# Later loads held until the first scores, and seven more warm-up products, in an eight-core transformer and state-space block

**Trace summary.** One profiled execution on the slowest core, in us unless ns is written; L12 is line 12 of the kernel. 1 busy time (PEld: TensorE's weight loads), 2 busy tenths in 40 slices (PEclk: granted clock), 3 DMA queues, 4 the chain that ended last, 5 costly groups with the idle time before them and its releaser, 6 DMA issues. The chain is left out here.

```text
span 262.8 us, 3364 instructions; the slowest of 8 cores (253.9 to 262.8 us)
## 1 busy us (share of the span) xinstructions
PE 207.6 (79%) x1146; PEld 114.8 (44%) x1146; DVE 189.5 (72%) x261; ACT 158.9 (60%) x290; POOL 140.3 (53%) x120
## 2 busy tenths in 40 slices
PE   6795499999999999956996889636962968298582
PEld 6551143121286697842562456102720533164361
DVE  4139955869775572899948999789499985974422
ACT  3265466999647935885659746974156296710292
POOL 3058515800045003069997999999569987600100
PEclk9589959999999999995899599985899597779998
DMA  5999300000000001828400000000000000001001
GB/s 145 287 298 263 92 4 0 2 0 1 2 0 4 0 2 44 280 105 238 185 0 1 0 1 2 0 0 0 0 2 0 0 1 0 0 2 41 0 2 40
DMA packets 9575, 13.46 MB, mean 51 GB/s; under 512 B 2772, under 2 KB 7188, under 8 KB 9556
## 3 DMA queue, kind: packets, MB, share of 16 engines
q1 hardware_dynamic: 9556, 13.21, 16.6%
HBM read 12.62 MB, written 0.59 MB: 50 GB/s over the span
## 5 line engine op out<-in xcount | busy, mean ns | idle before, releaser
L451 POOL TENSOR_TENSOR arena<-qk,arena 128x1020 f32<-128x1020 f32 (+1 forms) x31 | 72.9, 2353 | 18.1 <-DVE arena L1015 11.7
L1041 DVE TENSOR_TENSOR_SCAN arena<-ps,arena 128x512 f32<-128x512 f32 x64 | 74.1, 1204 | 7.4 <-ACT ps L669 7.3
L669 ACT ACTIVATE ps<-h_lo,vec 128x255 f32<-128x255 f32 x128 | 54.5, 469 | 32.8 <-DVE arena L1041 32.7
L1503 PE MATMUL ps<-arena,cst 64*64 64x512 f32 x256 | 39.2, 703 | 13.0 <-DVE arena L1049 11.5
L612 ACT ACTIVATE arena<-ps 128x1536 f32<-128x1536 f32 (+1 forms) x22 | 30.4, 1414 | 7.7 <-PE ps L1343 7.1
L1474 PE MATMUL ps<-qk,cst 128*128 128x256 f32 x44 | 17.6, 539 | 18.6 <-DVE arena L1049 18.6
L1049 DVE TENSOR_TENSOR arena<-arena,ps 128x1024 f32<-128x1024 f32 (+1 forms) x23 | 26.4, 1150 | 1.6 <-PE ps L1503 1.5
L484 POOL TENSOR_TENSOR arena<-arena 128x1024 f32<-128x1024 f32 x10 | 23.5, 2354 | 5.7 <-DVE arena L1041 5.7
L1474 PEld LDWEIGHTS ps<-qk,cst 128*128 128x128 f32 x44 | 10.2, 254 | 29.8 <-DVE arena L1049 27.7
L1503 PEld LDWEIGHTS ps<-arena,cst 64*64 64x64 f32 x256 | 8.5, 150 | 27.9 <-DVE arena L1049 14.1
L425 POOL TENSOR_SCALAR qk<-cst,vec 128x128 f32<-128x128 f32 x8 | 4.8, 617 | 23.8 <-DVE arena L953 23.8
(11 more groups left out here) (166 smaller groups left out, 383.5 us busy)
## 6 DMA issues: line engine op xcount, KB each, us to landing
arena<-bc_rows SPq DMA_DIRECT2D x8, 512.0 KB, 6.6
arena<-bc_rows SPq DMA_DIRECT2D x10, 128.0 KB, 3.9
h_hi<-in_w1t SPq DMA_DIRECT2D x1, 1024.0 KB, 12.8
h_lo<-in_w2t SPq DMA_DIRECT2D x1, 1024.0 KB, 15.7
win<-in_w_in SPq DMA_DIRECT2D x1, 768.0 KB, 8.5
xa<-in_x SPq DMA_DIRECT2D x2, 256.0 KB, 3.0
wqkv<-in_w_qkv SPq DMA_DIRECT2D x1, 512.0 KB, 7.5
arena<-in_rope SPq DMA_DIRECT2D x1, 512.0 KB, 9.3
```

The source lines that it names most:

```text
L451: g.tensor_tensor(states[i % DEEP][:, :, first:CT], du[:, c, :, first:CT], bbc[:, c, n, first:CT].unsqueeze(1).to_broadcast([P, DT, CT - f ...
L669: ins = a.activation(ps[:, DECAY_BANKS[k % len(DECAY_BANKS)], e * CT + 1:(e + 1) * CT], delta[:, c, d, 1:CT], ACT.Exp, scale=aneg[:, d, n: ...
L1041: v.tensor_tensor_scan(flat, ps[:, DECAY_BANKS[k % len(DECAY_BANKS)], :], flat, 0.0, ALU.mult, ALU.add).then_inc(s["scan"], 1)
L1503: ins = mm(out_[o * HR:(o + 1) * HR], weights[rows_, rows_], src[rows_], start=start, stop=stop, skip_group_check=True)
```

**Old kernel.**

- median of 3 runs (lowest, highest): 262.45 us (261.57, 265.34)
- the profiled execution: time, span of its slowest core: 264.63 us, 262.8 us (core 4)
- spans of cores 0 to 7: 261.0, 256.1, 258.9, 259.4, 262.8, 253.9, 257.9, 259.0 us
- mean granted clock of cores 0 to 7: 0.876, 0.895, 0.895, 0.897, 0.885, 0.892, 0.907, 0.895
- busy: PE, DVE, ACT, POOL: 79%, 72%, 60%, 53% of the span
- DMA share at 20 to 25, 25 to 30, 30 to 35, 35 to 40 us: 0.99, 0.56, 0.14, 0.00
- issue of `rows` by SyncE: from 7.30 us, for 7.18 us
- idle of TensorE ahead of the first scores: 3.26 us, put down to issue; the scores start at 32.89 us

**Computes.**

```python
x = x + attn_a(_layernorm(x), w_qkv, q_scale, k_scale, w_proj, b_proj)
x = x + ffn(_layernorm(x), W1, b1, W2, b2)
x = x + attn_b(_layernorm(x), W_in, K_conv, b_conv, W_x, W_dt, b_dt, A_log, D, W_out, b_out)
x = x + ffn(_layernorm(x), W1, b1, W2, b2)

# attn_a
qkv = jnp.einsum('bnc,cd->bnd', x, w_qkv).reshape(B, N, 3, NUM_HEADS, HEAD_DIM)
q, k = _rmsnorm(q, q_scale), _rmsnorm(k, k_scale)
q, k = _apply_rope(q, k)
logits = jnp.einsum('bqhd,bkhd->bhqk', q * HEAD_DIM ** (-0.5), k)
out = jnp.einsum('bhqk,bkhd->bqhd', jax.nn.softmax(logits), v).reshape(B, N, C)
out = jnp.einsum('bnc,cd->bnd', out, w_proj) + b_proj
# ffn: the weights are rounded to -1, 0, 1 by their mean absolute value
h = jax.nn.relu(jnp.einsum('bsd,fd->bsf', x, _quantize(W1)) + b1)
out = jnp.einsum('bsf,df->bsd', h, _quantize(W2)) + b2
# attn_b: a scan over time with 512 channels of 16 states, between W_in and W_out
```

**Modification.** SyncE waits for the first unit of scores before it issues `rows` and all loads behind it. The warm-up ahead of the transposes has 14 products in place of 11, and 4 more products stand between the transposes and the wait for the weights of queries and keys.

```diff
             load("parts", parts[:, :, :, :], t["parts"])
             load("w1", ldw1, t["w1t"].rearrange("(c p) n -> p c n", p=P))
             load("w2", ldw2, t["w2t"].rearrange("(f p) n -> p f n", p=P))
+            sp.wait_ge(s["score"], 1)
             load("rows", rows[:, :, :].rearrange("p a n -> p (a n)"), t["rows"].partition_broadcast(P))
             load("wproj", wproj[:, :, :], t["w_proj"])
...
             pe.wait_ge(s["setup_p"], 1)
-            keep_warm(11)
+            keep_warm(14)
             pe.wait_ge(s["ld_cst"], LD)
             ln_transposes(0, 0)
+            keep_warm(4)
             pe.wait_ge(s["ld_wqk"], LD)
```

**Effect.** New time over old: 1.0305, so slower.

The changed kernel took 271.22 us (median of 6 runs, 270.59 to 271.35), the kernel before 263.57 us (6 runs, 261.57 to 265.34). The ratio is 1.0305, 95% interval 1.0228 to 1.0382: 3% slower. The ratio goes by two of the six executions, in which neither die as a whole was behind; all six took the same time within 0.8 us and show the same thing.

What follows compares the result with a forecast made beforehand. TensorE's start path and the slowest core set the time: core 4 gains 3.4 us to about 259.4, core 3 slips to about 260.5, so 262.45 falls 1.5 to 2. Forecast 261.0 us, range 258.7 to 263.4.

Steps and rivals of the forecast that it cites:

- the one from the start to the end: First scores to kernel end: core 4 ends 3.4 us earlier, core 3 at about 260.5; 262.45 us falls 1.5 to 2.
- The path to a slower end that was named: Kernel start: clock falls anyway, four products take 3.2 us against a 0.82 gap, total 264.8 us; chance of slower 0.04.
- The early gain: TensorE's start on core 4: shorter pauses keep the clock up, so its path runs 3.4 us earlier.
- that sum: Core 4's start: 6.14 - 2.6 + 0.7 - 0.8 = 3.4 us earlier, for projections, transposes and the push-back.
- The sixteen projection matmuls: Query and key projections at the start, core 4: shrink from 6.14 to about 2.6 us at core 5's rate.
- The transposes: TensorE's transposes before the projections, 1.55 us: shrink by some 0.7 us if the clock stays up.
- The four products: Behind the transposes: take 1.6 us, fill the 0.82 us gap, push projections back about 0.8 us, 1.4 on some cores.
- That the loads move nothing: Loads of 1.8 MB moved from before 29 to about 34 us, landing by 50 us: counted as nothing either way.
- the branch ahead of the scores: Where TensorE waits for its branch before attention: quieter memory gains at most some tenths of a us.

Runs made afterwards that it cites:

- the first comparison: The changed kernel, both parts, against the kernel before, six runs each on an unknown chip: 271.22 us against 263.57 us, ratio 1.0305.
- The attempt to set the cores of a pair apart: Against the changed kernel, ten more products of ones right before the first scores on cores 1, 3, 5 and 7 only: 263.90 us.

**Why the prediction was wrong.**

**The main cause.** The forecast was 261.0 us, 1.5 us faster; the changed kernel took 271.22 us, against 263.57 before. In it TensorE of whole pairs of neighbouring cores is granted 0.81 of full speed from about 36 to about 197 us, through attention, the first feed-forward layer and most of the scan ("limited" below). A core to which this happens took 268.6 us (median of 28), one to which it doesn't 256.9 us (median of 20), and with at least one pair in every execution the slowest core is always such a core. In all runs of the whole change, on two known chips and in the first comparison, 18 executions of 18 had limited cores; of the kernel before 14 of 58, and none of the 6 beside which the change was first measured. The 3% are this difference in how often the limit comes. They aren't work that the change adds: the cores without the limit were shorter than the median core of the kernel before (258.95 us). And on a third chip, where the kernel before was limited too in 6 executions of 7, the changed kernel wasn't the slower one (271.36 against 275.37 us).

**The step that failed** was the one from the start to the end. Everything behind the first scores was taken as unchanged, so that an earlier start would end earlier, and the slowest core would be one at about 260.5 us. In its place the limited cores took 11.7 us more than the others. The path to a slower end that was named, a clock that falls to half at the start and makes the four added products cost 2.4 us (264.8 us), was the wrong one: in the first 20 us the clock held. It was granted a third level later, on another stretch of the kernel, and that cost five times as much. Beside the 260.5 us forecast for the slowest core, the longest of the 20 cores without the limit took 259.7 us; no execution of the whole change was free of it.

**The early gain was right in kind.** The forecast was that shorter pauses keep the clock up through the projections of the slow cores, 3.4 us earlier on core 4. At the end of the projections that core was 3.1 us earlier, and at its first scores 4.3 us (28.56 against 32.89 us). In the four profiled executions of the whole change and of the change with the loads held still longer, no core showed a dip of the clock in the first 20 us; in the kernel before three of eight did, and with the wait but eleven warm-up products four of eight. (With ten further products behind the whole change, one core of sixteen showed one.) Three terms of that sum were mis-sized, and partly made up for each other. The sixteen projection matmuls were put at 2.6 us by the count in one microsecond of core 5 and took 3.62, and on core 5 they had taken 3.72 before. The transposes were to gain 0.7 us and gained 0.16 (1.55 to 1.39 us). The four products were put at 1.6 us by the mean of the first eleven, and took 1.06; the projections started 0.6 us earlier in place of 0.8 later.

**That the loads move nothing was wrong at the start and right later.** The forecast gave at most some tenths for the branch ahead of the scores. With the loads in flight up to 28 us, cores waited there for up to 3.26 us before, and up to 4.02 us with the added warm-up alone. With the loads held, the wait was never over 1.81 us in the runs of the wait alone and of the whole change. Quiet queues are not all of it: with ten further products before the scores, which half of the cores jumped over, these cores waited 2.3 to 3.2 us with the loads held. The late loads hurt nothing, though they are 2.4 MB by their issues and not 1.8 as forecast. GpSimd had its bias rows in time (it added them at 42.9 us on core 3). With the loads held until after 47 us it stood idle for them for 9 to 12 us, and the cores without the limit still took 257.0 us.

**What sets it off: shown in part.** Loads beside the scores are not needed: with them held until after 47 us, the clock fell at 35.5 us all the same, while no load ran, and 6 executions of 6 were limited. Fewer cores were, though (18 of 48 against 34 of 48 on the same chip), so that the loads add to it isn't ruled out. What the change does ahead of that moment is to make the cores alike: the first scores started at 27.4 to 33.2 us before, and within 1.3 to 1.7 us of each other in the four executions with both parts. With only one of the two the cores were still 2.1 to 3.1 us apart, in four executions. Of the pairs in the four with both parts, the ten limited ones started their scores 0.02 to 1.06 us apart by their own spans, the six others 0.7 to 1.6 us. That fits a limit on what cores draw together, but it is an association, and not a strict one: with the warm-up alone, pairs 0.08 us apart on the chip that limits seldom and 0.47 us apart on the one that limits often had full clock. The attempt to set the cores of a pair apart failed to do so. Ten further products of ones before the scores, on all cores, left pairs 0.0 to 1.2 us apart, and none of 10 executions was limited. So either being together isn't enough, or the chip of that run is hard to limit; the whole change never ran on that chip, where the kernel before was limited in 6 of 37.

**Open** is also whether one part is enough on other chips. On the chip where the kernel before was limited in 6 of 7, the warm-up alone was limited in 2 of 4 and the whole change in 6 of 6; four executions don't tell these apart. The wait alone was tried only on the chip that limits seldom (1 of 11).

**What to carry to other kernels.**

When all cores run one kernel, look at the granted clock of every core over the whole span, not only where the change acts. Smoothing the start gained 2 us on the core without the limit (258.95 to 256.9 us in the first comparison; on the third chip nothing, 258.15 against 258.25) and each limited core lost 11.7 us. A level of 0.81 that stays for 160 us is another thing than the 0.50 that the slow cores showed at the start: the added warm-up products took those dips away, and 18 executions of 18 still had the 0.81. Count in how many executions it shows, on more than one chip and beside the kernel before, since one comparison can find it in 0 of 6 and another in 6 of 7 for the same kernel.

**What the runs showed of the hardware.**

- The 0.81 comes on pairs of neighbouring cores, 35.1 to 36.4 us after the start in four profiled executions and 6 to 8 us after the first scores, and leaves at 196.3 to 198.4 us. On core 3 it left while TensorE was busy without a gap (2.00 of 2.00 us from 196 to 198 us). While it lasts, the dips to 0.50 go on beside it (0.51 in 190 to 192 us of core 4). By the Trainium skill, "TensorE: Matmul & The Clock Gate", Part 1, such a limiter is driven by current and so by the data. No run here varied the data.
- How often it comes differs between chips for the same program: 6 of 37, 2 of 8 and 6 of 7 executions.
- The wait at the branch was up to 4.02 us with loads in flight and at most 1.81 us with them held and nothing else changed there. With a second block to jump over it was 2.3 to 3.2 us even with the loads held.
- A product of ones costs less once TensorE has run for some microseconds: 0.38 to 0.46 us each for the first eleven, 0.27 for the four behind the transposes, 0.24 for ten before the scores. The granted clock is shown as 1.00 already beside the first ones.
